# Spare products ahead of TensorE's jump, VectorE's jump in chunk 3, one weight tile cast on GpSimd, and a correction added ahead of the maximum

## The edit

Four things move. TensorE's spare products stand ahead of its jump over the rerun. VectorE's jump over its rerun moves from its start to behind the second sequence of chunk 3. GpSimd casts weight tile 6, which VectorE cast before, ahead of its last transfer of x rows, and TensorE waits for it by a semaphore of its own. The second half of the correction of sequence 1 is added before the wait for the candidate's value, not behind the scales.

```diff
@@ -103,12 +103,14 @@
 
 
 UNUSED_PRODUCTS = 34
+RERUN_BEHIND = (3, 1)
 
 
 FP8E4_MAX = 240.0
 
 CAST_BY_ACT = (0, KT - 1)
 CAST_FIRST = 2
+CAST_BY_POOL = KT - 2
 
 
 def adaln_ffn(nc, x_t, x_rows, consts, W, wb_rows, A, B, B_halves, block_fold, weight, bias, out):
@@ -323,7 +325,7 @@
 
     corr_done, corrected, magic_ready, rounded, quantised = (
         sem("corr_done"), sem("corrected"), sem("magic_ready"), sem("rounded"), sem("quantised"))
-    cast_by_act, cast_by_dve = sem("cast_by_act"), sem("cast_by_dve")
+    cast_by_act, cast_by_dve, cast_by_pool = sem("cast_by_act"), sem("cast_by_dve"), sem("cast_by_pool")
     inverse_ready = sem("inverse_ready")
     own_landed_again = [sem(f"own_landed_again_{j}") for j in range(PER_CHUNK)]
     wide_magic_ready, wide_rounded, wide_quantised = (
@@ -547,6 +549,9 @@
                                          ).then_inc(cand_w_landed, 16)
 
 
+            pool.wait_ge(inverse_ready, 1)
+            nc.gpsimd.tensor_tensor(weight_q8[:, CAST_BY_POOL, :], weight_f[:, CAST_BY_POOL, :],
+                                    inv[:, :].broadcast_to([P, D]), ALU.mult, saturate=False).then_inc(cast_by_pool, 1)
             add_x_rows(PER_CHUNK - 1)
 
         @blk.tensor
@@ -781,6 +786,8 @@
                             if j == 0 and n == 0:
                                 if run:
                                     pe.wait_ge(wide_quantised, k + 1)
+                                elif k == CAST_BY_POOL:
+                                    pe.wait_ge(cast_by_pool, 1)
                                 elif k in CAST_BY_ACT:
                                     pe.wait_ge(cast_by_act, CAST_BY_ACT.index(k) + 1)
                                 else:
@@ -794,6 +801,10 @@
                             if (j, n, k) in turns:
                                 turn_q(turns[j, n, k], run)
 
+            pe.wait_ge(ones_ready, 1)
+            for _ in range(UNUSED_PRODUCTS):
+                nc.tensor.matmul(side[:, 0:2 * P], ones_bf[:, :], ones[:, :].bitcast(bf16), start=True, stop=True)
+
             with rerun_laid_out(pe, "pe"):
                 for r in range(BATCH):
                     exact(r)
@@ -803,10 +814,6 @@
                 pe.wait_ge(inverse_ready, 2)
                 turn_q(0, 1)
                 products2(1)
-
-            pe.wait_ge(ones_ready, 1)
-            for _ in range(UNUSED_PRODUCTS):
-                nc.tensor.matmul(side[:, 0:2 * P], ones_bf[:, :], ones[:, :].bitcast(bf16), start=True, stop=True)
 
             pe.wait_ge(x_first_ready, 1)
             pe.wait_ge(w_first_ready, 1)
@@ -1303,46 +1310,6 @@
                         nc.vector.scalar_tensor_tensor(res[run][j][:, part], ps, rescale[:, 0:1], res[run][j][:, part],
                                                        ALU.mult, ALU.add).then_inc(out_ready, 1)
 
-            steps.update(sem=dve_step_again, made=0)
-            with rerun_laid_out(dve, "dve"):
-                dve.wait_ge(a_hi_ready, 2)
-                nc.vector.tensor_tensor(a_lo, a_land[:, :, :], a_hi.bitcast(f32), ALU.subtract).then_inc(a_lo_ready, 1)
-                dve.wait_ge(b_hi_ready, 2)
...
-                outputs_of(1)
-            steps.update(sem=dve_step, made=0)
-
             dve.wait_ge(ones_set, 1)
             nc.vector.tensor_copy(ones_bf[:, :], ones[:, :]).then_inc(ones_ready, 1)
             dve.wait_ge(x_first_landed, 16)
@@ -1372,6 +1339,48 @@
                 nc.vector.tensor_scalar(packed_rows[rows, :], by_pair[rows, i, :], float(RANK), packed_col[rows, :],
                                         ALU.mult, ALU.add).then_inc(packed_rows_ready, 1)
 
+            def lay_out_rerun():
+                made = steps["made"]
+                steps.update(sem=dve_step_again, made=0)
+                with rerun_laid_out(dve, "dve"):
+                    dve.wait_ge(a_hi_ready, 2)
+                    nc.vector.tensor_tensor(a_lo, a_land[:, :, :], a_hi.bitcast(f32), ALU.subtract).then_inc(a_lo_ready, 1)
...
+                    outputs_of(1)
+                steps.update(sem=dve_step, made=made)
+
             for c in range(CHUNKS):
                 for k in FIRST_MAX.get(c, ()):
                     weight_max(k)
@@ -1396,6 +1405,8 @@
 
                         screened_16 = tok_max[:, PER_CHUNK:OWN * PER_CHUNK]
                         then(nc.vector.tensor_scalar(screened_16, screened_16, 1.0 / HALF_SCALE, None, ALU.mult))
+                    if (c, j) == RERUN_BEHIND:
+                        lay_out_rerun()
                     for task in BETWEEN.get((c, j), ()):
                         name, _, n = task.partition(" ")
                         between[name](int(n or 0))
@@ -1497,13 +1508,13 @@
                     then(summed)
             nc.vector.tensor_reduce(cand_value[:, :], cand_sums[:, :], AX.X, ALU.add).then_inc(cand_value_ready, 1)
 
+            add_correction(*second_half)
             dve.wait_ge(cand_value_turned, 1)
             then(nc.vector.tensor_reduce(amax[:, :], side[:, HALF + P:HALF + 2 * P], AX.X, ALU.max,
                                          apply_absolute_value=True))
 
 
             scales(0)
-            add_correction(*second_half)
 
             def cast(first, last):
                 for k in range(first + 1, last + 1):
@@ -1512,7 +1523,7 @@
 
             cast(0, CAST_FIRST)
             quantise_h(0)
-            cast(CAST_FIRST, KT - len(CAST_BY_ACT))
+            cast(CAST_FIRST, CAST_BY_POOL - 1)
             quantise_h(1)
             quantise_h(2)
```

## The program it belongs to

```python
def cond(x, W, A, Bm, scalings, adapter_idx):
    H = einsum('btd,od->bto', x, W)
    xa = einsum('btd,brd->btr', x, A[adapter_idx])
    delta = einsum('btr,bor->bto', xa, Bm[adapter_idx])
    return H + delta * scalings[adapter_idx][:, None, None]

def ffn(h, weight, bias):
    amax_x, amax_w = max(abs(h)), max(abs(weight))
    x_scale = amax_x / (448 * 0.8)
    w_scale = maximum(amax_x, amax_w) / (448 * 0.8)
    h_dq = (h / x_scale).astype(float8_e4m3fn).astype(float32) * x_scale
    w_dq = (weight / w_scale).astype(float8_e4m3fn).astype(float32) * w_scale
    return einsum('bsd,od->bso', h_dq, w_dq) + bias

out = x + ffn(cond(x, W, A, Bm, scalings, idx), weight, bias)
```

## Baseline

| | before |
|---|---|
| time, median of 3 | 219.46 us |
| profiled execution, its own time | 219.16 us |
| its span on the slowest core | 216.9 us |
| TensorE busy | 206.5 us (95%) |
| VectorE busy | 145.4 us (67%) |
| ScalarE busy | 110.1 us (51%) |
| GpSimd busy | 64.1 us (30%) |
| granted TensorE clock, mean of the core | 1.000 |
| GpSimd, one conversion of a W tile to fp16 (L481) | 2.894 us |
| TensorE in the chain that ended last | 66% of the span |

### One profiled run, no edit

How to read it: one execution, slowest core, us unless ns; L and a number is a source line. 1 busy time by engine, 2 the same in 40 slices (tenths; PEclk the granted TensorE clock), 3 DMA queues, 4 the chain that set the end, 5 groups by cost and what they waited for, 6 DMA issues and landing times.

```text
span 216.9 us, 2723 instructions; the slowest of 8 cores (214.5 to 216.9 us)
## 1 busy us (share of the span) xinstructions
PE 206.5 (95%) x1024; PEld 124.0 (57%) x1026; DVE 145.4 (67%) x223; ACT 110.1 (51%) x114; POOL 64.1 (30%) x43
## 2 busy tenths in 40 slices
PE   0999979999999999999999999999999999999994
PEld 0787867644444443444444444469777888885443
DVE  0185776736695492587672975898996526579893
ACT  2266565279596548596394427742130041069820
POOL 0199995013183261461460214040000101010000
PEclk9999999999999999999999999999999999999999
DMA  4999998507999999339149119961000300443046
GB/s 66 312 335 323 331 341 283 169 0 174 303 307 317 314 326 267 139 66 306 67 126 272 39 53 281 181 139 50 0 3 0 97 0 3 135 94 74 0 166 225
DMA packets 11265, 36.25 MB, mean 167 GB/s; under 512 B 1392, under 2 KB 1904, under 8 KB 11248
## 3 DMA queue, kind: packets, MB, share of 16 engines
q1 hardware_dynamic: 9360, 30.19, 44.2%
q0 software_dynamic: 1600, 5.31, 10.8%
q10 hardware_dynamic: 288, 0.52, 1.3%
HBM read 33.66 MB, written 2.36 MB: 166 GB/s over the span
## 4 chain that ended last, share of the span: by engine, by line
PE 66%; DMA 16%; DVE 7%; SPq 4%; ACT 3%; issue 2%; ACTq 0%
PE h_ps L608 27%; DMA x_land<-in_x_t 8%; DMA a_land<-in_A 8%; PE h_ps L610 8%; PE h_ps L702 7%; PE h_ps L790 5%; PE side L587 3%; SPq L396 2%; DVE weight_q L1510 2%; PE side L592 2%; PE h_ps L912 2%; ACT x L956 1%; PE h_ps L627 1%; SPq L392 1%; DVE q L1287 1%
## 5 line engine op out<-in xcount | busy, mean ns | idle before, releaser
L608 PE MATMUL h_ps<-w,x 128*128 128x512 f16 x384 | 86.8, 379 | 0.1
L608 PEld LDWEIGHTS h_ps<-w,x 128*128 128x128 f16 x384 | 37.1, 98 | 45.1 <-issue 1.4
L1194 DVE TENSOR_REDUCE tok_max<-h_ps 128x1 f32<-128x1024 f32 x29 | 34.8, 1220 | 24.7 <-PE h_ps L627 19.4
L964 ACT ACTIVATE sq<-x 128x2048 bf16<-128x2048 f16 x12 | 22.9, 1906 | 20.3 <-DVE sq_sum L1200 20.3
L610 PE MATMUL h_ps<-w_hi,x_hi 128*128 128x512 f32 x112 | 28.3, 396 | 0.0
L956 ACT ACTIVATE x<-x_land 128x1024 f16<-128x1024 f32 x24 | 24.0, 1047 | 5.3 <-DMA x_land<-in_x_t 5.3
L481 POOL TENSOR_SCALAR w<-w_land 128x1024 f16<-128x1024 f32 x8 | 23.0, 2894 | 9.1 <-DMA w_land<-in_W 9.1
L503 POOL DMA_INDIRECT b_packed<-b_rows,packed_rows x10 | 10.0, 999 | 49.0 <-PE h_ps L627 41.1
L610 PEld LDWEIGHTS h_ps<-w_hi,x_hi 128*128 128x128 f32 x112 | 20.7, 188 | 5.0 <-issue 0.9
L1199 DVE TENSOR_TENSOR sq<-sq 128x1024 bf16<-128x1024 bf16 x16 | 18.3, 1144 | 6.0 <-ACT sq L964 5.9
L513 POOL TENSOR_TENSOR w_sq_sum<-w_sq_sum,w_sq 128x1152 bf16<-128x1152 bf16 x7 | 16.6, 2373 | 0.1
(11 more groups left out here) (205 smaller groups left out, 265.7 us busy)
## 6 DMA issues: line engine op xcount, KB each, us to landing
x_land<-in_x_t SPq DMA_DIRECT2D x31, 512.0 KB, 6.9
weight_f<-in_weight SPq DMA_DIRECT2D x8, 512.0 KB, 15.8
w_land<-in_W SPq DMA_DIRECT2D x7, 512.0 KB, 12.6
res<-in_bias SPq DMA_DIRECT2D x4, 512.0 KB, 5.6
res<-in_x_rows POOLq DMA_DIRECT2D x4, 512.0 KB, 7.8
out<-res SPq DMA_DIRECT2D x7, 256.0 KB, 2.4
a_land<-in_A SPq DMA_DIRECT2D x1, 512.0 KB, 16.8
b_land<-in_B SPq DMA_DIRECT2D x1, 512.0 KB, 17.6
```

Of the source, the lines that this page charges most:

```text
L608: nc.tensor.matmul(ps[:, hs], x_16[:, c % 2, k, tok(j)], w_16[:, k, hs], start=k == 0, stop=False)
L964: nc.scalar.activation(sq[:, :, :], rounded_x, ACT.Square).then_inc(squared, 1)
L1194: nc.vector.tensor_reduce(tok_max[:, n:n + 1], h, AX.X, ALU.max, apply_absolute_value=True).then_inc(screened, 1)
```

## Measured

Change in run time: +0.98%.

The changed kernel takes 221.50 us (median of 10) against 219.35 us (median of 10) for the kernel before on the same chip: ratio 1.0098, 95% interval 1.0077 to 1.0119, so about 2.1 us slower. The forecast of 219.3 us missed. One of the ten executions of the changed kernel (255.52 us) fell into a slow state of the chip, with a granted clock of 0.81 on the slowest cores, and the ratio leaves it out.

What follows compares the result with a forecast made beforehand. The prediction took TensorE as the limit from about 34 us to the last product. Its terms summed as 219.46 - 0.4 (one cast less) + 0.2 (sharing SBUF) = 219.3 us, range 218.3 to 220.9.

Steps and rivals of the forecast that it cites:

- The start brings 0: Start of the kernel: TensorE's first real product stays near 11.5 us or somewhat later, within 1.23 us of slack: 0.
- strongest way to the other side: Start: TensorE's jump takes over 6 us or its clock falls, using up the slack: about 221 us; slower had chance 0.26.
- The length of the jump: Start: TensorE's jump over the rerun, behind the spare products, lasts from about 7.5 to 11.5 us.
- VectorE's jump in chunk 3: Chunk 3: a jump of about 4 us makes the maxima some 1.3 us late; three PSUM buffers absorb it: 0.
- The correction ahead of the maximum: End: the 0.69 us correction fits VectorE's 0.90 us wait, but the first rounding waits for ScalarE: about 0.
- One cast less on VectorE: End: saves 0.68 us ahead of the second quantised sequence, of which about 0.4 us come out.
- Sharing between GpSimd and VectorE: End: sharing SBUF with GpSimd's cast of about 2.9 us may stretch VectorE's two roundings by 0.1 to 0.3 us.

## Afterwards

### Why the prediction was wrong

**The main cause.** The kernel became slower because TensorE stood idle for 5.98 us in the profiled core (3.5 to 6.0 us over the cores) between its spare products and its first real one, and did its first 5.4 us of real work (12.62 to 18.0 us) at the lower clock, 1.2 GHz. The spare products ran early, but the jump over the rerun, which had been ahead of them, now stood between them and the real work. With the spare products alone put back behind the jump the kernel took 219.41 us against 219.19 us for the kernel before (ratio 1.0017), where the full change has 1.0098.

**How much of it is the clock, how much the delay.** The first real product came 1.07 us later (11.55 to 12.62 us). The kernel before with 44 spare products instead of 34 began just as late (12.77 us), but behind a busy TensorE; it reached the products with A at 29.42 us and took 219.59 us (ratio 1.0037). The kernel before with none, started at 11.06 us behind an idle TensorE, needed 19.06 us from its first product to A instead of 16.65 us and took 221.10 us (ratio 1.0132). So the low clock costs 2.4 us in these slowest cores; over the eight cores the way from the first product to A takes 16.91 us with 44 spare products, 18.59 us with none and 18.70 us in the changed kernel, which makes it 1.7 to 1.8 us in the mean. The account of the slowest core closes: in the kernel before TensorE had finished its products ahead of A at 28.36 us (the last starts at 28.13 us, and they stand 0.23 us apart), and 28.36 + 1.07 + 2.4 = 31.83 us, against 31.79 us seen. The whole times carry something else as well: with 44 spare products and with none, the profiled slowest core was 0.8 and 1.6 us longer than in the kernel before although its last output began no later (213.66 and 214.05 against 214.09 us). No run explains that part, so the price of the clock is taken from the starts of the products and not from the times.

The Trainium skill, "TensorE: Matmul & The Clock Gate", section "What's actually happening", says that a gate halves the array's clock after idling, from 2.4 to 1.2 GHz. The trace agrees: 0.50 granted behind the gap, and products 0.43 us apart instead of 0.23 us.

**"The start brings 0", the step that failed.** The prediction put TensorE's jump at about 4 us, the first product near 11.5 us or somewhat later, and took the 1.23 us that TensorE waited for the split of A in the kernel before as enough slack. It put the start at nothing; the start cost 2.04 us at the products with A. The chain before was read rightly (that wait was real, and it was there again, 0.72 us, with the spare products back behind the jump). What was not priced is that the idle stretch undoes what the spare products are there for. The prediction did name this as its strongest way to the other side, with a time of about 221 us, and gave it too little weight: the gap was certain from its own numbers (spare products done by about 7.5 us, jump to 11.5 us), and the only open question was the clock. The range ended at 220.9 us, below the measured 221.5 us.

**The length of the jump: right in the mean.** The prediction read about 4 us out of VectorE's 4.38 us before its first cast. Behind the spare products TensorE stood for 3.5 to 6.0 us, 4.5 us in the mean of the cores and 5.98 us in the slowest. With the spare products put back behind the jump, and the ones ready at 1.2 us, they began at 4.3 to 5.8 us over the cores, so at the start the jump takes at most that long. The prediction feared that loaded transfers would lengthen the jump. Transfers did run at 352 to 423 GB/s in the gap, and in the profiled core an instruction transfer falls between 10 and 11 us, but no run took the load away, and the mean doesn't show a longer jump. Why one core needs 3.5 us and another 6.0 us stays open.

**VectorE's jump in chunk 3, as predicted or better.** The prediction had VectorE jump while it waits for TensorE in the middle of chunk 3, and the maxima come 1.3 us late at no cost. It brings 0, as forecast: the wait for TensorE that covers it was 2.68 us after and 2.70 us before. The forecast lateness of 1.3 us did not even arise.

**The correction ahead of the maximum: right.** Adding the second half of the correction before the wait for the candidate's value was forecast to bring about 0, since the first rounding waits for ScalarE. With it in place and the seventh tile cast on VectorE again, the way from the reduction of the maximum to the first quantised sequence was 4.31 us, against 4.32 us before.

**One cast less on VectorE: right, and larger.** It was forecast to return about 0.4 us ahead of the second quantised sequence. The lag of 1.10 us at the first sequence (5.42 against 4.32 us from the reduction) is 0.53 us at the last output (23.76 against 23.23 us), so 0.57 us come back. No run has the cast less without the stretched casts in front of it, so this is the return of a chain that was already late.

**Sharing between GpSimd and VectorE: right in kind, wrong in place and size.** The prediction gave 0.1 to 0.3 us, on the roundings, although by its own times GpSimd's cast (192 to 195 us) lay over VectorE's casts from 192.61 us on as well. It also put GpSimd's cast at 2.9 us, from its conversions of W; it took 1.89 us. It was VectorE's two casts that stretched, from 1.41 to 3.08 us, and pushed the first rounding back by 1.10 us. Net of the cast saved, moving the tile to GpSimd costs 0.53 us, where a gain of about 0.2 us was forecast. With the tile cast on VectorE again the two casts took 1.42 us and the last output came 23.22 us behind the reduction. With GpSimd's cast held back until those casts were done, the rounding took 2.58 us instead of 1.22 us, the last output came 24.00 us behind the reduction, and the kernel took 222.01 us against 219.62 us.

The Trainium skill, "SBUF — State Buffer", section "Who interferes with whom", says that GpSimd's only ports are VectorE's second pair, and that where an instruction of VectorE's needs that pair too, the engine that issued first holds it for its whole instruction while the other is blocked. The trace agrees within 0.2 us: GpSimd's cast begins 0.02 us ahead of VectorE's and ends at 195.94 us and VectorE's pair of casts 1.21 us later, where the pair takes 1.41 us by itself; in the run with the later cast GpSimd ends at 197.06 us and the rounding beside it 1.08 us later, where it takes 1.22 us by itself. Had each begun only when GpSimd was done, they would have ended 0.20 and 0.14 us later than they did.

### What to carry to other kernels

Spare products are worth something only if TensorE goes from them straight into its real work (the kernel before took 219.19 us with 34 right ahead of the work and 221.10 us with none; the changed kernel with its seventh tile cast on VectorE, which has 34 ahead of a gap, took 220.87 us); a jump over a large block belongs ahead of them, and where another engine has an idle stretch longer than its jump, the jump can hide there. When a change moves idle time of TensorE instead of removing it, ask at which clock the next products run, not only whether the delay fits in the slack. An elementwise tile given to GpSimd saves VectorE's time only if VectorE has nothing critical beside it: here 0.7 us of work moved away cost 1.67 us on what stayed.

### What the runs showed of the hardware that was not expected

The granted clock in the rows can read 1.00 while TensorE runs at half its pace. In the kernel without spare products it reads 1.00 from 12 to 16 us, with 6 products in 2 us, the same as under 0.50 in the changed kernel; and its 425 ns between products against 227 ns say what the column doesn't. So the clock is best read from the distance of equal products as well.

The cost of VectorE's jump depends on where it stands. At the start of the kernel VectorE's first cast came at 4.38 us with the jump ahead of it and at 0.97 us without it, so the jump costs 3.4 us there; in chunk 3, where transfers moved 3 GB/s between 92 and 94.8 us, it fits into 2.68 us that VectorE waits for TensorE anyway. Whether the traffic or something else makes the difference no run shows.
